# Layer norms whose tokens TensorE centres in PSUM, and unread products of a feed-forward placed anew

## The diff under test

The mean is no longer subtracted on VectorE. TensorE multiplies x with `centre` (identity less mean) instead of `mean_w`, so that its product is the centred half; it stays in PSUM, and both ScalarE's square and VectorE's scale read it there. The eight instructions of L1430 and the tile's copy in SBUF are gone. VectorE makes `centre` at the start of the program, and TensorE's first product waits for it. As a centred half holds its bank until it is scaled, other products have new banks and waits. Pieces moved on three engines, and the unread products of `keep_running` have other places and numbers.

```diff
+        def centre_bank(n, h):
+            return half(pC if n == 3 and h else pA, 1 if n == 3 else h)
         def var_bank(n, h):
-            if n == 2:
-                return half(pC if h else pA, h)
-            return half(pC if n == 4 else pB, h)
+            return half(pC if n == 2 and h else pB, 1 if n == 2 else h)
...
-            def ln_mean(n, h):
-                mm(half(pA, h), mean_w, half(x, h)).then_inc(s.ln_mean, 1)
+            def ln_centre(n, h):
+                mm(centre_bank(n, h), centre, half(x, h)).then_inc(s.ln_xc, 1)
...
-            pe.wait_ge(s.const_in, 16)
+            pe.wait_ge(s.centre_set, 1)
...
                 if j == 0:
-                    pe.wait_ge(s.ln_xc, 4)
                     pe.wait_ge(s.ln_done, 3)
-                elif j >= 2:
+                elif j == 1:
+                    pe.wait_ge(s.ln_ln, 4)
+                else:
                     pe.wait_ge(s.s_scaled, j - 1)
...
-                    last = mm((pD if j == 1 else pA)[:, 256 * i:256 * i + 256], wq[:, cc * P:(cc + 1) * P],
+                    last = mm((pD if j == 0 else pB if j == 1 else pA)[:, 256 * i:256 * i + 256], wq[:, cc * P:(cc + 1) * P],
...
                 if t >= 1:
                     pe.wait_ge(s.s_scaled, t)
+                else:
+                    pe.wait_ge(s.ln_done, 4)
...
             x_q(0)
+            ln_var(1, 1)
             x_k(1)
             x_q(1)
-            ln_var(1, 1)
             x_scores(0)
...
-            context_keys(0)
             x_wo(TILES - 1)
...
-            ln_mean(2, 1)
+            ln_centre(2, 1)
+            pe.wait_ge(s.r_q, 1)
+            nc.tensor.transpose(pB[:, P:P + 64].bitcast(BF16), r8T[:], ident16[:]).then_inc(s.r_qs, 1)
+            pe.wait_ge(s.r_dg, 1)
+            mm(pB[:, 2 * P:3 * P], mean_w, r_diag).then_inc(s.r_row_p, 1)
+            ln_var(2, 1)
+            context_keys(0)
             context_keys(1)
-            ln_var(2, 1)
+            pe.wait_ge(s.r_row_s, 1)
             context_values()
...
-            keep_running(1)
+            pe.wait_ge(s.kv_done, 1)
             spread_max(0)
             keep_running(2)
...
+            keep_running(2)
             spread_max(2)
+            keep_running(2)
             pe.wait_ge(s.f_rec, 3)
             keep_running(1)
             spread_max(3)
+            keep_running(1)
             pe.wait_ge(s.f_rec, 4)
+            keep_running(5)
+            spread_max(4)
             keep_running(2)
-            spread_max(4)
-            keep_running(1)
             pe.wait_ge(s.up_q, 2)
...
-            ln_mean(3, 1)
+            ln_centre(3, 1)
             ln_var(3, 1)
-            pe.wait_ge(s.ln_done, 7)
+            keep_running(1)
...
             pe.wait_ge(s.ln_ln, 8)
             project(0)
-            keep_running(2)
-            pe.wait_ge(s.ln_xc, 8)
+            keep_running(1)
+            pe.wait_ge(s.ln_done, 8)
             scores(0)
...
-                nc.scalar.activation(half(sq, h), half(xc, h), ACT.Square).then_inc(s.ln_sq, 1)
+                nc.scalar.activation(half(sq, h), centre_bank(n, h), ACT.Square).then_inc(s.ln_sq, 1)
...
+            ln_square(2, 1)
+            ln_rstd(2, 1)
             keys_kept(0)
-            ln_square(2, 1)
             keys_kept(1)
-            ln_rstd(2, 1)
...
-            def ln_centre(n, h):
-                dve.wait_ge(s.ln_mean, 2 * n + h + 1)
-                v_.tensor_tensor(half(xc, h), half(x, h), half(pA, h), ALU.subtract).then_inc(s.ln_xc, 1)
...
-                o, a, b = half(xn, h), half(xc, h), half(sq, h)
+                o, a, b = half(xn, h), centre_bank(n, h), half(sq, h)
...
+            dve.wait_ge(s.const_in, 16)
+            v_.tensor_tensor(centre, ident, mean_w, ALU.subtract).then_inc(s.centre_set, 1)
...
+            ln_scale(1, 1)
             x_centred(0)
             x_keys(2)
-            ln_scale(1, 1)
...
-            for h in range(2):
-                dve.wait_ge(s.ln_done, 5 + h)
-                last = amax(half(xn, h), 1 + h)
-            link(last)
+            dve.wait_ge(s.ln_done, 5)
+            amax(half(xn, 0), 1)
+            last_weights(1)
+            ln_scale(2, 1)
+            dve.wait_ge(s.ln_done, 6)
+            link(amax(half(xn, 1), 2))
```

More of the change, by code:

```diff
@@ L641, in _ @@
             pe.wait_ge(s.x1_done, 2)
-            ln_mean(1, 1)
+            ln_centre(1, 1)
             x_k(0, range(2, 4))
@@ L733, in _ @@
             ln_var(2, 0)
-            nc.tensor.transpose(pB[:, 896:1024], l1w[:, 7 * P:8 * P], ident).then_inc(s.r_t, 1)
+            nc.tensor.transpose(pB[:, 0:P], l1w[:, 7 * P:8 * P], ident).then_inc(s.r_t, 1)
             def context_keys(h):
                 pe.wait_ge(s.l1_in, 16)
-                if h:
-                    pe.wait_ge(s.w_done, 1)
-                mm(half(pC if h else pB, 0), l1w[:, 4 * P:5 * P], half(ctx_all, h)).then_inc(s.kv_psum, 1)
+                mm(half(pC, 0) if h else half(pD, 1), l1w[:, 4 * P:5 * P], half(ctx_all, h)).then_inc(s.kv_psum, 1)
             def context_values():
@@ L1133, in x_queries @@
             def x_queries(j):
+                source = pA if j else pD
                 act.wait_ge(s.q_psum, j + 1)
@@ L1136, in x_queries @@
                     cc = 4 * (j % 2) + i
-                    last = nc.scalar.activation(q_x[j // 2 % 2][:, cc, :], pA[:, 256 * i:256 * i + 256], ACT.Identity,
+                    last = nc.scalar.activation(q_x[j // 2 % 2][:, cc, :], source[:, 256 * i:256 * i + 256], ACT.Identity,
                                                 bias=p("xbq", cc))
@@ L1182, in keys_kept @@
                 act.wait_ge(s.kv_psum, h + 1)
-                nc.scalar.activation(half(k1_ctx, h), half(pC if h else pB, 0), ACT.Copy).then_inc(s.kv_done, 1)
+                nc.scalar.activation(half(k1_ctx, h), half(pC, 0) if h else half(pD, 1), ACT.Copy).then_inc(s.kv_done, 1)
+            ln_square(2, 1)
+            ln_rstd(2, 1)
             keys_kept(0)
-            ln_square(2, 1)
             keys_kept(1)
-            ln_rstd(2, 1)
             nc.scalar.preload_act_table_set("sigmoid_and_others")
@@ L1391, in _ @@
             g.memset(v1_ctx.rearrange("p t b c d -> p (t b c) d")[:, :, 8:9], 1.0).then_inc(s.a_ones, 1)
-            g.tensor_tensor(centre, ident, mean_w, ALU.subtract).then_inc(s.a_ones, 1)
             def keys_by_head(n):
@@ L1437, in ln_scale @@
                 v_.tensor_tensor(o, a, b, ALU.mult).then_inc(s.ln_done, 1)
-            def layer_norm(n):
-                for h in range(2):
-                    ln_centre(n, h)
-                for h in range(2):
-                    ln_scale(n, h)
             link(v_.memset(scan_mask, 1.0))
             link(v_.memset(scan_mask.rearrange("p (b s) -> p b s", s=S)[:, :, 0:1], 0.0))
+            dve.wait_ge(s.const_in, 16)
+            v_.tensor_tensor(centre, ident, mean_w, ALU.subtract).then_inc(s.centre_set, 1)
             dve.wait_ge(s.consts_set, 2)
-            dve.wait_ge(s.x_in[0], 16)
-            ln_centre(0, 0)
-            dve.wait_ge(s.x_in[1], 16)
-            ln_centre(0, 1)
             dve.wait_ge(s.par_in, 16)
@@ L1686, in _ @@
             x_residual(TILES - 1)
-            dve.wait_ge(s.x2_done, TILES)
-            ln_centre(2, 1)
             ln_scale(2, 0)
-            last_weights(1)
-            ln_scale(2, 1)
             def amax(src, column=0):
```

41 lines of the change are left out of this document (13 added, 28 removed).

## The program it belongs to

```python
x = x + rwkv_time_mix(layernorm(x))          # 16 heads of 64, scan over time
x = x + box_attention(layernorm(x), ctx)     # 8 batches of 128 queries, bias from boxes
x = x + quantised_ffn(layernorm(x))          # int4 blocks, int16 activations
x = x + attention(layernorm(x))              # 16 heads of 8
x = x + cross_attention(layernorm(x), ctx)
x = x + int8_matmul(layernorm(x), rhs)

def layernorm(x):                            # over the 128 features of a token
    c = x - mean(x)
    return c / sqrt(mean(c * c) + 1e-5)

def act_qdq(x):                              # in the feed-forward, five times
    scale = max(max(abs(x)) / 32767, 1e-12)  # one maximum over the whole tensor
    return clip(round(x / scale), -32768, 32767) * scale
```

## Where the time went without the edit

| | us |
|---|---|
| median of 3 runs (364.56 to 365.57) | 364.59 |
| the profiled execution | 364.24 |
| its span in the profile | 362.5 |
| PE busy | 305.4 (84% of the span) |
| DVE busy | 282.2 (78%) |
| ACT busy | 214.8 (59%) |
| POOL busy | 83.7 (23%) |

### Profiler output for the unedited kernel

One profiled execution on the slowest core, in us unless ns is written; L12 is line 12 of the kernel. 1 busy time (PEld: TensorE's weight loads), 2 busy tenths in 40 slices (PEclk: granted clock), 3 DMA queues, 4 the chain that ended last, 5 costly groups with the idle time before them and its releaser, 6 DMA issues.

```text
span 362.5 us, 8272 instructions
## 1 busy us (share of the span) xinstructions
PE 305.4 (84%) x3406; PEld 178.5 (49%) x3406; DVE 282.2 (78%) x425; ACT 214.8 (59%) x363; POOL 83.7 (23%) x81
## 2 busy tenths in 40 slices
PE   5186989887899989999999898957779899999882
PEld 1032323222333467778877675422224577777761
DVE  2979999888899649879986845698842778998776
ACT  2939786868998534655457465578742445565431
POOL 4001656454667000001900000000001524222000
PEclk9776999999999999999999999995596999999997
DMA  5595000003567591000000000000000022210001
GB/s 168 192 276 239 1 1 0 2 0 66 90 147 158 99 294 77 5 0 4 2 2 2 2 4 0 3 0 0 0 0 0 2 40 33 36 21 4 4 2 58
DMA packets 31492, 18.41 MB, mean 51 GB/s; under 512 B 26464, under 2 KB 28768, under 8 KB 30816
## 3 DMA queue, kind: packets, MB, share of 16 engines
q1 hardware_dynamic: 31456, 17.89, 18.9%
HBM read 11.59 MB, written 5.24 MB: 46 GB/s over the span
## 4 chain that ended last, share of the span: by engine, by line
PE 55%; DVE 21%; ACT 13%; issue 6%; DMA 1%; SPq 1%; POOL 1%; DVEq 0%; ACTq 0%; POOLq 0%
PE psum L475 50%; PE psum L862 3%; PE psum L669 2%; ACT arena_b L1257 2%; ACT arena_a L1103 2%; ACT arena_b L1075 1%; ACT arena_b L1095 1%; DVE arena_a L1620 1%; ACT arena_a L1064 1%; DVE arena_a L1605 1%; DVE small L1610 1%; DVE arena_a L1612 1%; DVE small L1618 1%; ACT arena_b L1210 1%; DVE arena_b L1761 1%
## 5 line engine op out<-in xcount | busy, mean ns | idle before, releaser
L1360 POOL TENSOR_TENSOR arena_a<-arena_a,arena_b 128x1024 f32<-128x1024 f32 x15 | 31.8, 2120 | 45.9 <-DVE arena_b L1509 45.9
L475 PE MATMUL psum<-arena_b 64*64 64x9 f32 (+2 forms) x804 | 38.3, 289 | 1.9 <-ACT arena_b L1230 0.8
L1521 DVE TENSOR_TENSOR_SCAN arena_a<-arena_b,psum 128x512 f32<-128x512 f32 x32 | 37.3, 1205 | 0.3
L1803 DVE TENSOR_REDUCE small<-psum 128x16 f32<-128x1024 f32 x16 | 19.6, 1224 | 13.0 <-PE psum L475 12.5
L475 PEld LDWEIGHTS psum<-arena_b 64*64 64x64 f32 (+2 forms) x804 | 19.3, 138 | 17.9 <-issue 16.4
L475 PE MATMUL psum<-xc,logg 128*128 128x512 f32 x32 | 20.2, 718 | 8.3 <-DVE sq L1495 7.7
L1257 ACT ACTIVATE arena_b<-psum 128x512 f32<-128x512 f32 x32 | 17.5, 595 | 15.4 <-PE psum L862 15.4
L475 PE MATMUL psum<-arena_a 64*64 64x64 f32 (+1 forms) x576 | 25.2, 265 | 0.5 <-DVE arena_a L1640 0.5
L475 PEld LDWEIGHTS psum<-arena_a 64*64 64x64 f32 (+1 forms) x576 | 13.7, 140 | 15.8 <-issue 13.6
L475 PE MATMUL psum<-xw,const 128*128 128x512 f32 x24 | 17.8, 857 | 3.4 <-DVE small L1714 3.4
L1516 DVE SCALAR_TENSOR_TENSOR arena_b<-psum,par,arena_b 128x1024 f32<-128x1024 f32 x16 | 20.4, 1276 | 0.2
(11 more groups left out here) (238 smaller groups left out, 703.1 us busy)
## 6 DMA issues: line engine op xcount, KB each, us to landing
g_scratch<-arena_a SPq DMA_DIRECT2D x64, 64.0 KB, 2.6
logg<-g_scratch SPq DMA_DIRECT2D x4, 1024.0 KB, 6.1
logg<-in_rkvo SPq DMA_DIRECT2D x8, 256.0 KB, 4.4
xw<-in_xw SPq DMA_DIRECT2D x1, 2048.0 KB, 8.6
logg<-arena_a SPq DMA_DIRECT2D x8, 128.0 KB, 2.4
ffn_w<-in_ffn SPq DMA_DIRECT2D x1, 576.0 KB, 9.5
x<-in_xT SPq DMA_DIRECT2D x2, 256.0 KB, 3.5
arena_a<-in_ctxT SPq DMA_DIRECT2D x1, 512.0 KB, 4.3
```

Of the source, the lines that this page charges most:

```text
L475: return nc.tensor.matmul(o, l, r, start=start, stop=stop, **kw)
L1360: g.tensor_tensor(two, two, pairs[n % 3][:, :, HALF + 1:], ALU.add).then_inc(s.ab_done, 1)
L1521: return v_.tensor_tensor_scan(sums[n % 3][:, i * HALF:(i + 1) * HALF], pairs[n % 3][:, i, 0:HALF], scan_mask, 0.0, ALU.add, ALU.mult)
L1803: v_.tensor_reduce(mx.rearrange("p (r h) -> p r h", r=4), s4, axis=AX.X, op=ALU.max).then_inc(s.a_max, 1)
```

## Forecast, written ahead of the run

TensorE was taken as busiest, with the longest chain of waits on it for over half the span. Terms +0.35 + 1.0 - 1.1 - 1.2 - 4.4 = -5.35 us gave 359.2 us, range 357.3 to 362.0.

## Measured

The kernel now needs 1.6% less time.

The changed kernel takes 358.94 us (median of 4 runs, 358.62 to 364.35) against 364.57 before; the ratio of runs is 0.9837, with a 95% interval of 0.9813 to 0.9861. The profiled execution took 358.62, with a span of 356.8 instead of 362.5, and a mean granted clock of 0.981 instead of 0.937. Forecast were 359.2 and 357.3 to 362.0. In a later group of runs the same kernel had a median of 360.95 (10 runs, 358.32 to 361.43) beside 364.24 for before (27 runs): 0.9908, 0.9874 to 0.9942.

The account below looks back on a forecast made before the run.

Parts of the forecast that it names:

- Start: Kernel's start: TensorE waits for VectorE to make centre and hand it over, +0.35 us, bounds 0 and 0.5.
- Another two-input instruction of 128 x 128 on VectorE takes 0.27: Start: making centre was priced at 0.27 us, like another instruction of that size in the profile.
- Nothing covers it: Start: VectorE stands idle 1.78 us until SP's DMA lands at 21.96, so a later start is a later landing.
- Box attention: Norm ahead of the box attention: centred halves hold banks and the scores wait for the scale, +1.0 us, bounds 0.7 and 1.35.
- Norm ahead of the feed-forward: Subtraction and context_keys(0) leave the path and the first spread comes earlier, -1.1 us, bounds -0.9 and -1.75.
- feed-forward: Feed-forward: unread products hold TensorE's clock, -0.6 us at two spreads and -0.6 at the down products, -1.2 together.
- Norm ahead of the attention: Subtractions leave the chain (1.25 us), faster project(0) and scores, scores no longer held by unread products: -4.4 us.
- the hold of the second unread product: Ahead of the attention's first scores: scores follow the spread keys, 278.46 less 276.35, -2.1 us.
- B: Rival, 0.22: the clock falls once in the feed-forward all the same, spread 0.3 to 2.8 behind the maximum; say 361.1 us.
- the first sign of being wrong: Feed-forward: the prediction is wrong if the clock is at 0.50 while the five unread products run.
- D: Rival, 0.11: costs at the start and in the box attention are hidden, 1.35 us less, 357.9.
- C: Rival, 0.11: the clock holds in the feed-forward but falls ahead of the attention, 1.4 us more, 360.6.

Follow-up runs that it names:

- e5: The changed kernel run again as it is, for comparison; median 360.95 us (10 runs), profiled execution 361.10.
- e4: The changed kernel with one wait more: GpSimd's first product (t_rem) waits for centre; 358.86 us (6 runs).
- e3: The changed kernel with the norm ahead of the box attention as in the kernel before (VectorE subtracts); 358.34 us (6 runs).
- e6: The changed kernel with the box attention's norm as before, t_rem waiting for centre, and both context_keys behind the spread ahead of the feed-forward; 357.54 us.
- e1: The changed kernel with the feed-forward's unread products back in the places they had before; 361.07 us (11 runs).
- e2: The kernel before with only the unread products of the feed-forward and the norm ahead of the attention placed as after; 360.31 us (11 runs).
- e11: The kernel before run again as it is, for a second profile; 362.63 us (10 runs).
- e9: The changed kernel with two unread products between x_q(1) and the box attention's first scores; 359.45 us (6 runs).
- e10: The changed kernel with the first norm as before: VectorE subtracts, centre is made beside it and awaited before the second norm; 360.5 us (6 runs).
- e7: The changed kernel with ten unread products instead of five ahead of spread_max(4); 363.05 us (10 runs).
- e8: The changed kernel with two unread products instead of five ahead of spread_max(4); 359.82 us (12 runs).

## Afterwards

### Why the prediction was right, and where it was not

The time came out near the forecast, and four of the five terms within 0.2 of the first profile; the start's is as near if the fold itself is read, and 0.36 off from the constants on. Part of this is luck. The start's term came out by two errors that cancelled, and the kernel before was read from one execution in which the clock fell ahead of the attention too. In the later group the medians are 3.29 apart, where 5.35 was forecast. Point by point:

*Start.* Two steps failed. "Another two-input instruction of 128 x 128 on VectorE takes 0.27" holds only where GpSimd doesn't work on SBUF too: `t_rem` began 0.03 earlier and ended at 5.27, `centre` at 5.42. The Trainium skill has this, SBUF — State Buffer, 🔬 SBUF: two separate sides: a VectorE instruction with two SBUF inputs and a GpSimd instruction that reads SBUF share a port, and the second waits for the first one's end. The rows agree in the main (1.15 beside, 0.29 alone), though `centre` ended only 0.15 behind `t_rem`. The other step is "Nothing covers it": the prediction put nothing in for TensorE's clock in this stage. Timeline of the kernel before, up to its first logarithm:

```profile
5.88 0.50 PEld L475 LDWEIGHTS psum<-x,const 128*128 128x128 f32 x2 [1.37 <-DMA x<-in_xT]
...
7.75 2.96 PE L475 MATMUL psum<-sq,const 128*128 128x512 f32 x4
...
9.80 0.69 ACT L1003 ACTIVATE sq<-psum,eps 128x512 f32<-128x512 f32 x1 [0.38 <-PE psum L475]
```

From TensorE's first product to its first variance product it took 3.74 before, and 2.05 from there to the logarithm. In the first profile of the changed kernel these were 3.46 and 1.06, as the variances ran at the faster clock: of a start that was 1.46 late, 0.28 and 0.99 came back, and 0.19 was left. In e5 TensorE began at 5.34, 1.33 late; the two pieces took 3.58 and 1.95, and 1.07 of the delay was left. So the small cost in the first profile was luck. The wait for the second half of x, 1.37 in the first row, hid little, since its weight load waited beside the first half's products: the four mean records took 3.95 with that wait, and 3.78 in e4. What the change costs at the start is between 0 and 1.3, by the clock of the variances; my bounds were 0 and 0.5.

*Box attention.* The term was right (+0.88 of 1.0, and e3 gives 0.91 back), so the Trainium skill's "Evacuate promptly" (PSUM — Partial Sum Buffer, Summary: rules for kernel authors) would have served this norm better, as weighed. Ahead of the attention it would not: there leaving the halves in PSUM gained 1.28. What the term lacked is the clock: I counted the scores' wait as time, and not as an idle TensorE behind which the next products may run slow, 1.6 in three of seven.

*Norm ahead of the feed-forward and feed-forward.* As forecast. The norm's term was read from the trace, where the first spread waits 1.23 for TensorE; no run takes this part back alone, but in e6, with both `context_keys` behind the spread, it comes 0.58 earlier. e1 and e2 show that the feed-forward's gain is the placing's alone.

*Norm ahead of the attention.* The size was right for the execution that I had. But the split was not: I priced the hold of the second unread product at 2.1. With the clock up (e11 against e2) its place is worth 9.82 - 9.64 = 0.18; 12.83 - 9.82 = 3.01 is the clock, and 1.28 the centring. Against e11 the whole term would have been 9.82 - 8.36 = 1.46, so its size hung on the fall ahead of the attention.

*Rivals.* B's fall in the feed-forward is common: in five of the ten profiled executions with the new places (e2, e3, e4, e9, e10) the clock was at 1.2 GHz for a stretch between 247 and 252. In four of them the unread products ahead of the last maximum were running, so the first sign of being wrong that the prediction named did come, if not in the first profile. It cost almost nothing, and not 0.3 to 2.8: the stage took 38.78 to 38.81 in e2, e3 and e4 and 38.96 in e9; the 0.35 more of e10 lies ahead of its fall. The six products still ended about when the maximum was there. e7 shows the price where they don't. D came half true by luck, at the start of the first profile, and not in the box attention. C was in none of ten executions. The sentence of the Trainium skill quoted in the prediction, that the monitor "doesn't reset when your kernel starts", fits: the same code had three speeds (e5). But I let it speak of the feed-forward alone, and the differences that cost time sat at the start and in the box attention.

### What to carry to other kernels

Price a wait of TensorE twice: as time, and as a place behind which the clock may fall; one execution won't show the second, so profile the same kernel more than once, the one before the change too, before trusting a term of a microsecond. Such a gap can be filled with unread products that end before the wait does (e9, one profile); count where they end (e7, e8). When an operation moves to another place, look for what runs on the other engine there: the 0.27 of one stage was 1.15 in the next.

### What was unexpected of the hardware

The clock fell behind 2.01 us of idle TensorE in three executions and held in four, at the same idle; and it rose at 262 in one execution and near 265 in another (e1), after nearly the same records on TensorE from 246 on. In e3 it was at 1.2 GHz from 337 to 350, which cost 5.1 us in a stage that took the same time within 0.2 in all other profiled executions. VectorE's 128 x 128 subtraction took 1.15 us beside a GpSimd instruction of 1.03, 0.29 alone.
